# A sixteen-sequence decoder on one core: the context's values projected ahead and kept in DRAM, and a new order inside the latent step

### Which function is being tuned?

```python
x = layer_norm(ctx, ln_x_w, ln_x_b)               # the context's rows
latents = layer_norm(latents, ln_l_w, ln_l_b)     # the decoder's own rows, after layer norm
q = latents @ Wq                                  # 128 x 512: 8 heads of 64
k, v = split(concatenate([x, latents]) @ Wkv)     # keys and values of both
q, k = l2norm(q) * q_scale, l2norm(k) * k_scale
attn = softmax(where(full_mask, q @ k.T * 8.0, -big))     # 128 x 256 a head
x_res += layer_norm((attn @ v) @ Wo, ln_o_w, ln_o_b)
# then: mx_quantize(layer_norm(x_res)) in blocks of 32 to fp6, times a quantised weight, plus bias, added
```

### What does the change do?

The context is normalised in place, its moments taken by VectorE in the first attention, its rows scaled by ScalarE during cross attention, and it is transposed there in four groups. Its 16 value blocks are projected at the end of cross attention, in the hidden layer, and in the first steps of the causal stage (in place of matmuls that nobody read), copied by ScalarE, stored to DRAM (`ctx_v`) and loaded again, one block for each latent step. In a latent step the context's keys are projected right behind the own keys, ScalarE takes the third raw copy ahead of the first exponentials and the root ahead of the second ones, and VectorE runs fp6 parts 0 and 1 (seven operations) ahead of the first quotient.

```diff
@@ sync engine
-            for b in range(B):
-                sp_until.wait_ge("m_out", b + 1)
-                sp.dma_start(out[b], x_res[:, b, :]).then_inc(s_("stored"), 16)
+            for n in range(B):
+                sp_until.wait_ge("v_out", n + 1)
+                sp.dma_start(ctx_v[n], vout[n % 4].rearrange("p h e -> p (h e)")).then_inc(s_(f"v_stored{n % 4}"), 16)
...
+                    sp_until.wait_ge("l_pv", 2 * (n - 1))
+                    sp.dma_start(va[n % 2][:, 0, :, :].rearrange("p h e -> p (h e)"), ctx_v[n]).then_inc(s_(f"v_in{n % 2}"), 16)
@@ tensor engine
+            def ctx_turn(g):
...
+                for k in range(4):
+                    last = transpose(M[g % 2][:, k * T:(k + 1) * T], ctx[:, 4 * g + k, :], ident[:, :])
+                last.then_inc(s_("v_T"), 1)
...
+            def ctx_value(n, bank):
...
+                pe_until.wait_ge("v_out", n if n >= 12 else n - 1 if n < 5 else n)
+                put(bank, ctx[:, n, :], lwkv[:, INNER:]).then_inc(s_("v_v"), 1)
@@ cross attention
+                if u == 33:
+                    ctx_value(0, M[0][:, :])
...
+                if 29 <= u < 29 + G:
+                    ctx_turn(u - 29)
@@ hidden layer
+                for n in range(1, 5):
+                    ctx_value(n, M[n % 2][:, :])
                 whole_max(M[2], sc[:, 4:5], "b_amax", "b_arow", "b_atop", "b_gmax")
...
+                    ctx_value(6 + g, M[2][:, :])
...
+                for n in (10, 11):
+                    ctx_value(n, M[2][:, :])
@@ causal attention
-                        unread(3)
+                        ctx_value(12 + (u + 7) // 2, OB[:, :])
@@ latent attention, tensor engine
                     if nxt:
                         put(M[1][:, :], lcT[n % 2][:, 0, :], lwkv[:, 0:INNER]).then_inc(s_("l_qk"), 1)
+                        pe_until.wait_ge("l_sq", 3 * n + 1)
+                        put(M[0][:, :], ctx[:, n, :], lwkv[:, 0:INNER]).then_inc(s_("l_qk"), 1)
                     if on:
                         l_max(c, 0)
                         l_scoresT(c, 0)
                         l_scores(c, 1)
                         l_shift(c, 0)
                     if nxt:
-                        pe_until.wait_ge("l_sq", 3 * n + 1)
-                        put(M[0][:, :], lcT[n % 2][:, 1, :], lwkv[:, 0:INNER]).then_inc(s_("l_qk"), 1)
                         pe_until.wait_ge("l_sq", 3 * n + 2)
                         put(M[1][:, :], lcT[n % 2][:, 0, :], lwkv[:, INNER:]).then_inc(s_("l_v"), 1)
...
-                        pe_until.wait_ge("l_sq", 3 * n + 3)
-                        put(M[0][:, :], lcT[n % 2][:, 1, :], lwkv[:, INNER:]).then_inc(s_("l_v"), 1)
@@ latent attention, scalar engine
                     if on:
                         l_max(c, 0)
-                        l_exps(c, 0)
                     if nxt:
                         l_raw(n, 2, 0)
                     if on:
+                        l_exps(c, 0)
                         l_max(c, 1)
...
+                    if nxt:
+                        l_rsqrt(n)
                     if on:
                         l_exps(c, 1)
@@ first attention, vector engine
+                    if u % 2 and 0 < u < 2 * B:
+                        n = u // 2
+                        link(v.bn_stats(cst[:, :], ctx[:, n, :]))
+                        link(v.bn_aggr(cmv[:, n, :], cst[:, :]))
@@ latent attention, vector engine
                         dve_until.wait_ge("l_gn", c)
+                        dve_until.wait_ge("l_ft", c - 1)
+                        fp6(fq[:, :], gn[:, :], "l_fq", (0, 1))
                     if on:
                         l_quotient(c, 0)
                     if c == B - 1:
                         l_quotient(c, 1)
                     if prev:
-                        dve_until.wait_ge("l_ft", c - 1)
-                        fp6(fq[:, :], gn[:, :], "l_fq")
+                        fp6(fq[:, :], gn[:, :], "l_fq", (2, 3))
```

More of the change, by code:

```diff
@@ L51, in decoder @@
         SHARED |= {f"d_{k}": (f"x_{k}", B) for k in ("pv", "oT", "wo", "x", "v", "vz", "mom", "rs", "T")}
+        SHARED |= {f"l_{k}": (f"a_{n}", NU) for k, n in (("S", "T"), ("mm", "W"), ("mT", "P"), ("ST", "sp"))}
+        SHARED |= {f"l_{k}": (f"a_{n}", B) for k, n in (("pv", "prod"), ("o", "gfT"), ("ot", "R"), ("wo", "gfz"),
+                                                       ("oT", "abT"), ("t", "bz"))}
         def s_(name):
@@ L180, in decoder @@
               .rearrange("p (f h e) -> p f h e", f=2, e=LD + 1) for t in (xnT, ghat)]
[L181 to L184, removed]
+        lcT = xcT
+        cst = sb("cst", [128, 6])
+        cmv = sb("cmv", [128, B, 2])
+        crs = sb("crs", [128, B, 2])
+        ctx_v = nc.dram_tensor("ctx_v", (B, 128, LH * (LD + 1)), fp32, kind="Internal").ap()
+        vout = [va[i][:, f, :, :] for i in range(2) for f in range(2)]
         lmx = many(2, "lmx", [128, 4])
@@ L264, in _ @@
             sp.dma_start(lwo[:, :, :], l_wo.rearrange("(c p) d -> p c d", p=128)).then_inc(s_("in_l"), 16)
-            for b in range(B):
-                sp_until.wait_ge("m_out", b + 1)
-                sp.dma_start(out[b], x_res[:, b, :]).then_inc(s_("stored"), 16)
+            sp_until.wait_ge("va_clear", 2)
+            for n in range(B):
+                sp_until.wait_ge("v_out", n + 1)
+                sp.dma_start(ctx_v[n], vout[n % 4].rearrange("p h e -> p (h e)")).then_inc(s_(f"v_stored{n % 4}"), 16)
+            for k in range(4):
+                sp.wait_ge(s_(f"v_stored{k}"), 16 * B // 4)
+            for n in range(B + 4):
+                if n < B:
+                    sp_until.wait_ge("l_pv", 2 * (n - 1))
+                    sp.dma_start(va[n % 2][:, 0, :, :].rearrange("p h e -> p (h e)"), ctx_v[n]).then_inc(s_(f"v_in{n % 2}"), 16)
+                b = n - 4
+                if b >= 0:
+                    sp_until.wait_ge("m_out", b + 1)
+                    sp.dma_start(out[b], x_res[:, b, :]).then_inc(s_("stored"), 16)
             sp.wait_ge(s_("stored"), 16 * B)
@@ L480, in project @@
                 put(OB[:, 2 * T:3 * T], oT[c % 2][:, :], SQ[w]).then_inc(s_(ph + "_wo"), 1)
+            def ctx_turn(g):
+                if g < 2:
+                    pe_until.wait_ge(("x_vz", "x_rope")[g], B)
+                pe_until.wait_ge("v_cn", 4 * g + 4)
+                pe_until.wait_ge("v_cT", g - 1)
+                for k in range(4):
+                    last = transpose(M[g % 2][:, k * T:(k + 1) * T], ctx[:, 4 * g + k, :], ident[:, :])
+                last.then_inc(s_("v_T"), 1)
+            def ctx_value(n, bank):
+                if n == 0:
+                    pe.wait_ge(s_("in_l"), IN_L)
+                pe_until.wait_ge("v_cT", max(n // 4 + 1, min(3 + n, G)))
+                pe_until.wait_ge("v_out", n if n >= 12 else n - 1 if n < 5 else n)
+                put(bank, ctx[:, n, :], lwkv[:, INNER:]).then_inc(s_("v_v"), 1)
             def cross_attention(u):
+                if u == 33:
+                    ctx_value(0, M[0][:, :])
                 if u == -5:
@@ L529, in hidden_layer @@
             def hidden_layer():
+                for n in range(1, 5):
+                    ctx_value(n, M[n % 2][:, :])
                 whole_max(M[2], sc[:, 4:5], "b_amax", "b_arow", "b_atop", "b_gmax")
+                pe_until.wait_ge("b_scales", 1)
+                ctx_value(5, M[2][:, :])
                 for g in range(G):
@@ L533, in hidden_layer @@
                     pe_until.wait_ge("b_xqT", g)
+                    if g == 0:
+                        pe_until.wait_ge("v_out", 5)
                     wide = M[0][:, :].bitcast(bf16)
@@ L546, in hidden_layer @@
                         put(BB[2 * c + 1][0:m, :], wguT[:, CH + c, 0:m], xqT[:, :]).then_inc(s_("b_gu"), 1)
+                for n in (10, 11):
+                    ctx_value(n, M[2][:, :])
+                pe_until.wait_ge("v_out", 12)
                 whole_max(M[2], sc[:, 6:7], "b_hmax", "b_hrow", "b_htop", "b_hgmax")
             def causal_attention():
-                pe.wait_ge(s_("in_l"), IN_L)
                 pe_until.wait_ge("c_scale", 1)
@@ L559, in causal_attention @@
                         c = (u - 2) // 2
+                        if c == 0:
+                            pe_until.wait_ge("v_out", B)
                         if 0 <= c < B:
@@ L633, in l_pv @@
                 pe_until.wait_ge("l_P", 2 * (2 * c + v + 1))
-                pe_until.wait_ge("l_va", 2 * c + 2)
+                pe_until.wait_ge("l_va", c + 1)
+                pe.wait_ge(s_(f"v_in{c % 2}"), 16 * (c // 2 + 1))
                 pe_until.wait_ge("l_o", 2 * c + v)
@@ L651, in l_in @@
                 pe_until.wait_ge("d_ln", t + 1)
-                pe_until.wait_ge("l_cn", t + 1)
-                transpose(M[1][:, 0:T], xn_all[:, t, :], ident[:, :])
-                transpose(M[1][:, T:2 * T], cn[t % 2][:, :], ident[:, :]).then_inc(s_("l_in"), 1)
+                transpose(M[1][:, 0:T], xn_all[:, t, :], ident[:, :]).then_inc(s_("l_in"), 1)
```

(106 more changed lines are left out.)

### What does the profiler show before the change?

One profiled execution on the slowest core, in us unless ns is written; L12 is line 12 of the kernel. 1 busy time (PEld: TensorE's weight loads), 2 busy tenths in 40 slices (PEclk: granted clock), 3 DMA queues, 4 the chain that ended last, 5 costly groups with the idle time before them and its releaser, 6 DMA issues.

```text
span 762.9 us, 21787 instructions
## 1 busy us (share of the span) xinstructions
PE 688.1 (90%) x8604; PEld 456.5 (60%) x8604; DVE 593.7 (78%) x1456; ACT 416.5 (55%) x884; POOL 315.4 (41%) x513
## 2 busy tenths in 40 slices
PE   4899999988999984579999999999999999999995
PEld 4356655556666663236666646766666666666673
DVE  7868999986999995888997754577777777777765
ACT  2476656433444441537787776666656656566630
POOL 5256656663544542323655203433333333333231
PEclk9999999999999997679999999999999999999998
DMA  8200000000000000000000000000000000000000
GB/s 262 76 2 3 2 3 3 2 2 2 3 2 2 3 2 1 1 1 3 3 3 3 3 2 2 1 4 5 6 4 5 4 4 5 6 4 5 5 8 8
DMA packets 8648, 8.86 MB, mean 12 GB/s; under 512 B 1186, under 2 KB 7266, under 8 KB 8420
## 3 DMA queue, kind: packets, MB, share of 16 engines
q1 hardware_dynamic: 8548, 7.47, 3.2%
HBM read 6.42 MB, written 1.05 MB: 10 GB/s over the span
## 4 chain that ended last, share of the span: by engine, by line
PE 64%; DVE 27%; issue 5%; ACT 2%; POOL 1%; DMA 0%; SPq 0%; ACTq 0%; POOLq 0%; DVEq 0%
PE M L279 18%; PE sA L279 17%; PE OB L279 15%; PE sB L279 8%; DVE mx L1475 5%; DVE big L1445 4%; PE M L647 3%; DVE rden L1409 2%; DVE xn_all L1317 2%; DVE mm_hl L1482 2%; DVE fitr L1463 2%; PE M L724 1%; DVE big L1547 1%; DVE hmax L1550 1%; DVE mm_hl L1483 1%
## 5 line engine op out<-in xcount | busy, mean ns | idle before, releaser
L884 ACT ACTIVATE probs<-sB 128x1024 f32<-128x1024 f32 x64 | 65.8, 1028 | 44.7 <-PE sB L279 43.8
L1475 DVE TENSOR_REDUCE mx<-sA 128x8 f32<-128x1024 f32 x64 | 78.1, 1220 | 14.5 <-PE sA L279 13.6
L1107 POOL TENSOR_SCALAR rs<-mom 128x1 f32<-128x1 f32 (+1 forms) x100 | 19.6, 196 | 155.9 <-DVE mom L1314 150.3
L1242 POOL TENSOR_TENSOR big<-big,lr 128x512 f32<-128x512 f32 x48 | 48.7, 1044 | 66.7 <-ACT lr L1006 66.7
L279 PE MATMUL sA<-zz,qk 32*128 32x512 f32 x256 | 73.3, 643 | 0.1
L279 PE MATMUL sB<-zz,qk 32*128 32x512 f32 x256 | 73.3, 645 | 0.0
L279 PE MATMUL M<-lwkv,xcT 128*128 128x512 f32 x128 | 65.8, 614 | 0.0
L1111 POOL TENSOR_TENSOR rs<-rs,halves 128x1 f32<-128x1 f32 (+1 forms) x100 | 58.2, 582 | 8.3
L279 PE MATMUL OB<-probs,vz 128*32 128x128 f32 x1536 | 54.4, 284 | 4.0 <-DVE oT L1413 2.4
L866 ACT ACTIVATE probs<-big 128x1024 f32<-128x1024 f32 x32 | 33.7, 1054 | 34.8 <-DVE big L1445 34.8
L279 PE MATMUL OB<-probs,izero 128*32 128x128 f32 x1536 | 51.9, 276 | 0.0
(11 more groups left out here) (291 smaller groups left out, 1839.6 us busy)
## 6 DMA issues: line engine op xcount, KB each, us to landing
x_res<-x_dram SPq DMA_DIRECT2D x4, 256.0 KB, 4.0
wide_sb<-wide_in_dram SPq DMA_DIRECT2D x1, 1024.0 KB, 5.9
out_dram<-x_res SPq DMA_DIRECT2D x16, 64.0 KB, 1.5
lwkv<-l_wkv_dram SPq DMA_DIRECT2D x1, 512.0 KB
sqx_sb<-sq_x_dram SPq DMA_DIRECT2D x1, 384.0 KB, 6.5
rope_sb<-rope_in_dram SPq DMA_DIRECT2D x1, 320.0 KB, 8.7
sqd_sb<-sq_d_dram SPq DMA_DIRECT2D x1, 256.0 KB
lwq<-l_wq_dram SPq DMA_DIRECT2D x1, 256.0 KB
```

The costliest lines, as they stand in the source:

```text
L884: a(half_of(probs_of(ph, c), u), sB[:, :].rearrange("p (h t) -> p h t", t=T), ACT.Exp, scale=SCALE)\
L1242: p.tensor_tensor(qkn[n % 2][:, k, :].rearrange("p (h e) -> p h e", e=LD), qkr[n % 2][:, k, :].rearrange("p (h e) -> p h e", e=LD), spanne ...
L1475: v.tensor_reduce(mx[hf][:, :], sA[:, :].rearrange("p (h t) -> p h t", t=T), AX.X, ALU.max)\
```

### How long did it take before?

| what | value |
|---|---|
| three runs | 766.67 us median (764.99 to 771.86) |
| profiled execution | 764.66 us, span 762.9 us |
| busy, share of the span | PE 90%, PEld 60%, DVE 78%, ACT 55%, POOL 41% |
| chain that ended last | PE 64%, DVE 27%, issue 5%, ACT 2% |
| granted TensorE clock, mean | 0.968 of full speed |
| one latent step, second-half maximum to the next | 667.14 to 685.05, 17.91 us |

### What did the forecast say?

TensorE bounded the latent stage at 17.91 us a step; VectorE's delayed quotient would make it 19.7, 25 us over 14 steps. With 2 and 5 us ahead, less 1.5, the sum was 30 us: 795 us, 8 in 10 between 777 and 807.

### Faster or slower?

Slower: a run takes 11.8% more time than it did.

The changed kernel took 857.32 us (median of 4 runs, 850.8 to 858.91) against 766.22 us before (764.99 to 771.86): a ratio of 1.118, 95% interval 1.114 to 1.121. It is 91 us slower.

The account below looks back on a forecast made before the run.

Parts of the forecast that it names:

- a new loop of 19.7 us a step: Latent stage: maxima to quotient on VectorE, then TensorE's work to the next such scores; 1.8 us a step more.
- Its terms from the scores to the second product: Latent step: maxima to normalised row 4.8 us, seven fp6 operations 3.0, quotient 0.65; second product about 8.1 us after scores.
- the rest: Latent step, TensorE from second product to next such scores: 11.1 us before, context keys added, transposition removed, 11.7 us.
- The step that failed: Latent step: TensorE's work from second product to next such scores keeps its 11.1 us, with keys' 0.86 us added.
- 25 us for the wait: Latent stage: the longer loop costs 1.8 us a step, 25 us over 14 full steps.
- 5.5 us ahead of the latent stage: Earlier stages: 2 us for moments, 5 us for transpositions, values and copies, less 1.5 us in the causal stage.
- The rival: Latent stage: quotient's delay hidden, 1.0 us saved each step, 15 us against 6 lost ahead; 758 us; over 1% faster, 0.12.
- 7 us lost there and 1.5 given back: First attention's moments 2 us; cross attention's transpositions and hidden-layer values 5 us; first latent operations in causal stage return 1.5.

### Why the direction was right and the size wrong

The kernel became 91 us slower, and the main cause is the new place of seven fp6 operations in VectorE's stream. They stand ahead of the quotient of the first four heads, TensorE may not write that part of its output bank again before the quotient, and so it waited 2.9 us in each of the 13 steps between 500 and 800 us (38.0 us in all). With this order alone undone the kernel took 766.8 us instead of 857.3; with this order alone added to the old kernel it took 818.7 instead of 765.6. The larger part of the loss, 48.8 us, is not the wait but TensorE's granted clock, which fell to 0.50 at each wait; with the waits filled by matmuls that nobody reads the kernel took 802.7 us.

- The mechanism of the latent stage. The prediction let VectorE's run from the second half's scores to the quotient, with the seven operations in it, set a new loop of 19.7 us a step against 17.9. The loop is real: with the wait filled, so that the clock stayed full, a step took 20.4 us. Two sums of the prediction are slips. Its terms from the scores to the second product (4.8, 3.0 and 0.65 us) add up to 8.45 us and not to 8.1, and the rest (11.1 plus 0.86 less 0.11) to 11.85 and not 11.7; added rightly they give a step of 20.3 us, and 34 us over 14 steps instead of 25. Measured, the part up to the second product took 8.86 us (659.62 to 668.48): 4.3 up to the normalised row, 3.8 for the seven operations, 0.8 for the quotient and the handover. The seven were longer than their 3.0 us mostly by one of them, on 128x128 as int32: 0.95 us, where it had taken 0.36 in the kernel before.
- Why that operation was longer. It took 0.95 us in every full step of the three kernels in which it starts beside GpSimd's multiplication of the keys and queries (663.74 to 666.83 in the changed kernel), 0.36 us in the two in which it starts beside a GpSimd addition of 0.5 us, and 0.23 us with the new order alone undone, where it starts after both. The Trainium skill, "SBUF — State Buffer", section "SBUF: two separate sides", says that VectorE in a two-port mode and GpSimd take a shared pair of ports by an exclusive lock, the loser blocked for the whole instruction. The 0.95, 0.36 and 0.23 us agree; that this operation runs in such a mode no run shows.
- The step that failed: that TensorE's work behind the wait, from the second product to the next such scores, would take what it took before, 11.1 us and the keys' 0.86. It had no term for the clock. That part took 11.5 us with the wait filled, and 13.1 to 17.1 us in the changed kernel. There the granted clock stood at 0.50 (1.2 GHz) for 3.4 to 13.7 us around and behind each wait, 8.1 us on average, and full steps took from 22.0 us (3.4 us at the lower clock) to 25.9 us (13.7 us at it), 23.7 on average (308.6 us over 13), against 20.4 with the wait filled. Over the latent stage the clock cost 48.8 us (355.9 against 307.1) and the wait 33.1 us (307.1 against 274.0 with the order undone). The prediction had 25 us for the wait and nothing for the clock, and so ended at 795 instead of 857. The kernel with the filled wait, at 802.7, lies in the range that it gave, in part by luck: its wait was too small by its slips of addition, and it counted 5.5 us ahead of the latent stage that were not lost. The Trainium skill, "TensorE: Matmul & The Clock Gate", section "Loop structure matters more than you think", puts it so: "Whether your matmuls stay warm is determined by your loop nest"; here the 0.50 behind the waits and the 1.00 of the filled kernel agree.
- The rival, a saving of 1.0 us a step kept in full (758 us), did not come even without the new fp6 order. With it undone a step took 18.0 us, and TensorE had new waits of 1.0 us in it: 0.47 for the second half's maxima, 0.37 for the quotient, 0.16 for the fp6 rows. With the context's keys also back at their old place the kernel took 762.2 us, 0.4% under the kernel before (interval of the ratio 0.993 to 0.9995), 0.16 us a step; most of the rest of that saving went into a 0.5 us wait for GpSimd's normalised rows and a 0.2 us wait for VectorE's fp6 rows.
- The stages ahead. The prediction counted 7 us lost there and 1.5 given back. The moments fell into VectorE's gap, and a step of the first attention stayed at 8.06 us. From the first reciprocal of that attention to the first latent maximum it took 426.4 us before (40.2 to 466.6), 427.7 in the changed kernel (44.2 to 471.9), 423.2 with only the fp6 order undone (40.9 to 464.1), 425.8 with the keys back too, 430.5 with the wait filled, and 425.8 in the old kernel with the fp6 order alone: no loss that can be told from the spread. The 4 us by which the changed kernel's first reciprocal came later are not the change's. Its clock was at 0.50 from 36 to 46 us; so it was at 0.51 in the old kernel with the fp6 order alone changed, whose instructions there are those of the kernel before, and which had 1.00.

### What carries over to other kernels?

Work moved forward in one engine's in-order stream moves back all that stood behind it; before it is moved, look for the operation next in line that frees a buffer for the bounding engine, here a 0.65 us quotient. When a change makes TensorE wait in every step of a loop, price what follows the wait at the lower clock too: here that was more than the wait itself. Work taken from the bounding engine is gained only as far as the others are ahead of it: 1.0 us a step was taken off and 1.0 us of waits came in its place.

### What did the runs show of the hardware that was not expected?

- Waits of equal length had unlike effects on the clock. With TensorE waiting 2.9 us a step in both, the changed kernel had a stretch at the lower clock in every one of its full steps, of 3.4 to 13.7 us, and they all took 22.0 us or more, while eight of thirteen took 20.6 us and had none in the old kernel with the fp6 order alone, which has the value projection as further TensorE work in the step. That work was not tried by itself, and what decides in a single step stays open.
- The clock can stay low while TensorE is hardly idle: from 667.5 to 681.0 us of the changed kernel it was busy for 12.1 of 13.5 us, and the granted clock was 0.50 throughout.
- One VectorE operation on 128x128 as int32 took 0.23, 0.36 or 0.95 us, by the GpSimd operation that it started beside.
- Matmuls that nobody reads, 14 in each wait (2.97 us), made the kernel 55 us faster.
- In the lead-in of the first attention the clock stood at 0.50 over 36 to 46 us in some executions and at 1.00 in others with the same instructions; from the reciprocal of the weight scales to the first one of the attention it took 9.6 us in the three traces at 1.00 and 13.1 to 13.3 us in the three at 0.50.
